# Halved normalisations, separate recurrence rounds, zero-filled tails and filler matmuls in an eight-stage kernel

## The diff under test

Six things are changed.

1. Every norm is done in two halves of four tiles, one per batch: statistics, `bn_aggr`, epsilon, the power and the multiplication each begin for batch 0 before batch 1's statistics (`ln_variance`, `ln_rstd`).
2. Where two norms follow one another (2 and 3; 6 and 7), the second's variance is worked out from the first's, as variance times the square of the first factor, in three instructions of 128 x 4 per half (`normalise_twice`); the second statistics pass is gone.
3. f0's down tail and hidden tail are filled to 128 rows with zeros (three POOL memsets between a0's Wo product and norm 1), and both halves of the down product use 128 rows. Slot transposes move to banks 0 and 1, expert outputs to banks 2 and 3. The loads behind the tail's load on SP wait for the memsets.
4. f0's gathered rows are combined between the last shared steps (after the third, fourth and sixth, and once in the closing loop), not behind them.
5. In m1, round m of the recurrence waits for K of its half alone, then for V, then for R; round 0's exponentials stand before R's sigmoids on ACT. The Wo product is split by half: the first half runs during round 1. Wck is formed before Wcr, and its relus before Wcr's sigmoids.
6. PE gets 399 matmuls without a use, bf16, 128 x 512 (`keep_busy`): 19 in front of each of eight norms' transposes (`busy_until_normalised`: four after each quarter of the input, three after the variance), 10 and 14 before m1's mixed products, 80 before the second half of Wo, 100 in f1 before `turn_slots`, 24 in a3 before the scores.

```diff
+            def keep_busy(c, n):
+                for _ in range(n):
+                    pe.matmul(bank[c].rearrange("p (a c) -> p a c", a=ST), ident_bf[:], ones_bf[:].unsqueeze(1).broadcast_to([P, ST, P]),
+                              start=True, stop=True)
+
+            def busy_until_normalised(n, c, done=None, first=0, per=1):
+                for j in range(4):
+                    if done is not None:
+                        pe.wait_ge(done, first + per * (j + 1))
+                    keep_busy(c, 4)
+                pe.wait_ge(s_var, BATCH * n + BATCH)
+                keep_busy(c, 3)
+                pe.wait_ge(s_rstd, BATCH * n + 1)
...
             def ln_rstd(n):
-                pool.wait_ge(s_var, n + 1)
-                pool.tensor_tensor(rstd[:], var_eps[:], half_neg[:], ALU.pow).then_inc(s_rstd, 1)
+                for b in range(BATCH):
+                    o = slice(b * ST, (b + 1) * ST)
+                    pool.wait_ge(s_var, BATCH * n + b + 1)
+                    root = rstd_next if n in (3, 7) else rstd
+                    pool.tensor_tensor(root[:, o], var_eps[:, o], half_neg[:, o], ALU.pow).then_inc(s_rstd, 1)
...
             ln_rstd(0)
+            pool.wait_ge(s_wo_mm, 4)
+            ch.step(pool.memset(dn0[1][:], 0.0))
+            ch.step(pool.memset(hid0[0][:, 1, :], 0.0))
+            ch.sync()
+            pool.memset(hid0[1][:, 1, :], 0.0).then_inc(s_const, 1)
...
-                        pe.matmul(o, hid0[e % 2][:, 0, at:at + n], dn0[0][:, e, :], start=True, stop=False)
-                        mm = pe.matmul(o, hid0[e % 2][0:TAIL0, 1, at:at + n], dn0[1][:, e, :], start=False, stop=True)
+                        for c in range(2):
+                            mm = pe.matmul(o, hid0[e % 2][:, c, at:at + n], dn0[c][:, e, :], start=(c == 0), stop=(c == 1))
...
-                pe.wait_ge(s_y1, 2)
-                token_major(wT1["Wo"], kk, 0, KT, s_o1_mm)
+                pe.wait_ge(s_kvr, 6)
+                for c in range(4):
+                    open_sums(c)
+                for k in range(KT):
+                    if k == KT - 1:
+                        pe.wait_ge(s_ex, 8)
+                        keep_busy(6, 80)
+                    pe.wait_ge(s_y1, k + 1)
...
+                pe.wait_ge(ex.s_weight, ex.turn)
+                keep_busy(6, 100)
                 turn_slots(0)
...
-                    dve.wait_ge(s_kvr, 6)
+                    dve.wait_ge(s_kvr, m + 1)
...
+            def normalise_twice(n, src, dst, dst_next):
+                for b in range(BATCH):
+                    o = slice(b * ST, (b + 1) * ST)
+                    dve.wait_ge(s_rstd, BATCH * n + b + 1)
+                    ch.step(dve.tensor_tensor(meanvar[:, o, 1], meanvar[:, o, 1], rstd[:, o], ALU.mult))
+                    ch.sync()
+                    ch.step(dve.tensor_tensor(meanvar[:, o, 1], meanvar[:, o, 1], rstd[:, o], ALU.mult))
+                    ch.sync()
+                    dve.tensor_scalar(var_eps[:, o], meanvar[:, o, 1], LN_EPS, None, ALU.add).then_inc(s_var, 1)
```

More of the change, by code:

```diff
@@ L325, in build @@
         xk, xv, xr = (w.take(f"m1_x{c}", [P, KT, TOK]) for c in "kvr")
-        w.at = here
-        tm = [w.take(f"m1_t{i}", [P, BATCH, SEQ]) for i in range(6)]
+        we_t = w_even.fresh()
+        tm = [we_t.take(f"m1_t{i}", [P, BATCH, SEQ]) for i in range(6)]
         w.at = here
@@ L1311, in recurrence1 @@
                 feature_major(wT1["Wr"], xr, 0, KT, s_kvr_mm)
-                pe.wait_ge(s_y1, 2)
-                token_major(wT1["Wo"], kk, 0, KT, s_o1_mm)
+                pe.wait_ge(s_kvr, 6)
[6 more added lines that the diff above has]
+                    pe.wait_ge(s_y1, k + 1)
+                    for j in range(TT):
+                        mm = pe.matmul(bank[j // 2][:, (j % 2) * DM:(j % 2 + 1) * DM], kk[:, k, j * P:(j + 1) * P], wT1["Wo"][:, k, :],
+                                       start=False, stop=True, skip_group_check=True)
+                        if k == KT - 1 and j % 2:
+                            mm.then_inc(s_o1_mm, 1)
+                busy_until_normalised(4, 6, s_x1)
                 ln_turn(4, xb, 3)
-                pe.wait_ge(s_mix, 10)
-                token_major(wT1["Wcr"], cr, 0, KT, s_cr_mm)
+                keep_busy(6, 10)
+                pe.wait_ge(s_mix, 7)
+                keep_busy(6, 4)
                 pe.wait_ge(s_mix, 8)
@@ L2397, in experts1 @@
                 for c in range(4):
-                    combine(g, c)
+                    combine(g, c).then_inc(s_res, 1)
                     dve.wait_ge(s_res, ADDED["m1"] + c + 1)
```

116 lines of the change are left out of this document (72 added, 44 removed).

## The computation

```python
def _layernorm(x, axis=-1, eps=1e-05):
    m = jnp.mean(x, axis=axis, keepdims=True)
    v = jnp.var(x, axis=axis, keepdims=True)
    return (x - m) / jnp.sqrt(v + eps)
# x is [2, 512, 256]; in order, each as x = x + stage(_layernorm(x)):
# a0  attention, 16 heads of 128
# f0  8 experts of width 176, two chosen per token, at most 320 tokens each,
#     plus one shared gated MLP of width 704
# m1  RWKV: two more layernorms inside; k, v, r products, a recurrence over the
#     tokens (step: running maximum pp, sums aa and bb, exponentials), Wo;
#     then Wck, square of relu, Wcv, times sigmoid of Wcr
# f1  8 experts of width 1024, two per token, at most 256 tokens each
# m2  a selective state-space layer; begins with a root-mean-square norm
# f2  a gated MLP with ternary weights
# a3  attention, 32 heads of 8, 8 key heads
# f3  16 experts of width 128, all computed, two weighted in
```

## Where the time went without the edit

| | |
|---|---|
| median of 3 runs | 1892.96 us (1892.46 to 1897.58) |
| the profiled execution | 1902.49 us, span 1900.7 us |
| PE busy | 1482.8 us, 78% of the span |
| DVE busy | 1064.5 us, 56% |
| ACT busy | 521.1 us, 27% |
| POOL busy | 312.7 us, 16% |
| mean granted clock of PE | 0.897 of 2.4 GHz |

### Its profile

One profiled execution on the slowest core, in us unless ns is written; L12 is line 12 of the kernel. 1 busy time (PEld: TensorE's weight loads), 2 busy tenths in 40 slices (PEclk: granted clock), 3 DMA queues, 4 the chain that ended last, 5 costly groups with the idle time before them and its releaser, 6 DMA issues. The chain is left out here.

```text
span 1900.7 us, 18674 instructions
## 1 busy us (share of the span) xinstructions
PE 1482.8 (78%) x6620; PEld 973.2 (51%) x6620; DVE 1064.5 (56%) x1862; ACT 521.1 (27%) x954; POOL 312.7 (16%) x207
## 2 busy tenths in 40 slices
PE   6899999998896704946892746746778699997999
PEld 3476666676655403535772312212257355555887
DVE  4566666613224496233444799899834577754444
ACT  0033333301110310202221233233225155553221
POOL 1000000000303001021004436536545100000000
PEclk9999999998998756967996879979988799998999
DMA  5200000403222200013433012112100034200121
GB/s 158 64 17 17 11 17 11 116 1 103 79 62 60 87 0 0 1 67 122 150 136 90 2 55 77 66 34 73 49 14 1 21 83 121 48 5 18 62 62 61
DMA packets 94417, 105.57 MB, mean 56 GB/s; under 512 B 13925, under 2 KB 78041, under 8 KB 94222
## 3 DMA queue, kind: packets, MB, share of 16 engines
q1 hardware_dynamic: 91278, 96.39, 16.7%
q0 software_dynamic: 3072, 8.30, 1.4%
HBM read 83.65 MB, written 14.81 MB: 52 GB/s over the span
## 5 line engine op out<-in xcount | busy, mean ns | idle before, releaser
L1423 PE MATMUL psum<-m_state_c,ident 128*128 128x512 f32 x256 | 129.9, 631 | 70.7 <-POOL m_state_c L947 70.7
L947 POOL TENSOR_TENSOR m_state_c<-m_state,m_c 128x1024 f32<-128x1024 f32 x64 | 150.6, 2353 | 153.7 <-DVE m_state L2475 153.7
L886 POOL TENSOR_TENSOR rstd<-var_eps,half_neg 128x8 f32<-128x8 f32 x11 | 18.1, 1649 | 930.7 <-DVE var_eps L1978 924.2
L2475 DVE TENSOR_TENSOR_SCAN m_state<-m_decay,psum 128x512 f32<-128x512 f32 x128 | 149.2, 1208 | 4.8
L2572 DVE TENSOR_REDUCE a_max_pieces<-psum 128x4 f32<-128x512 f32 (+2 forms) x176 | 108.1, 639 | 51.2 <-PE psum L1535 31.3
L1896 ACT ACTIVATE a_probT<-psum 128x512 f32<-128x512 f32 (+1 forms) x176 | 97.3, 558 | 89.2 <-PE psum L1562 85.3
L1866 ACT ACTIVATE m_decay<-m_dt,m_A 128x1024 f32<-128x1024 f32 x64 | 73.3, 1148 | 153.5 <-DVE m_state L2475 146.0
L1423 PEld LDWEIGHTS psum<-m_state_c,ident 128*128 128x128 f32 x256 | 44.5, 193 | 135.6 <-POOL m_state_c L947 103.6
L2175 DVE TENSOR_TENSOR f_h<-f_silu,psum 128x512 f32<-128x512 f32 (+1 forms) x46 | 31.4, 686 | 113.5 <-ACT f_silu L1721 90.1
L1532 PE MATMUL psum<-a_k_stack,a_q_stack 96*128 96x512 f32 (+1 forms) x176 | 84.5, 490 | 5.4 <-DMA a_k_stack<-a_k_low 5.0
L1051 PE MATMUL psum<-kT,qT 128*128 128x512 f32 (+3 forms) x256 | 85.0, 454 | 0.0
(11 more groups left out here) (397 smaller groups left out, 3093.4 us busy)
## 6 DMA issues: line engine op xcount, KB each, us to landing
f_fc<-in_L_ffn_fc_w_dram SPq DMA_DIRECT2D x16, 1024.0 KB, 7.7
m_c<-m_c_rows SPq DMA_DIRECT2D x32, 512.0 KB, 3.6
f_share<-f_share_rows SPq DMA_DIRECT2D x32, 256.0 KB, 3.2
f_out_rows<-f_out SPq DMA_DIRECT2D x16, 256.0 KB, 2.2
f_slot_rows<-f_out SPq DMA_DIRECT2D x1, 2560.0 KB, 9.7
f_rows_in<-f_slot_rows SPq DMA_DIRECT2D x10, 256.0 KB, 3.0
wq<-in_L_attn_Wq_dram SPq DMA_DIRECT2D x16, 128.0 KB, 2.2
wkv<-in_L_attn_Wk_dram SPq DMA_DIRECT2D x16, 128.0 KB, 2.2
```

The source lines that it names most:

```text
L947: pool.tensor_tensor(hc2[c][:], h2[c][:], c_wide[v][:].rearrange("p (b s) -> p b s", b=BATCH), ALU.mult).then_inc(s_hc, 1)
L1423: mm = pe.matmul(bank[2 * c + b], ident[:], hc2[c][:, b, :], start=False, stop=True, skip_group_check=True)
L2475: ins = dve.tensor_tensor_scan(h2[c][:, b], dec2[c][:, b], bank[4 + 2 * c + b], 0.0, ALU.mult, ALU.add)
```

## A guess before measuring

PE, busy 78% of the span, bounds the kernel with its work and its standstills. Gains sum to 67.0 off the profiled 1902.5 us, 1835.5; the profile lies 9.5 above the median, so 1826, range 1800 to 1860.

## On the chip

The edit saved 2.9% of the run time.

The changed kernel takes 1839.83 us (median of 4, 1839.42 to 1840.54) against 1894.27 us before (median of the 4 runs made beside it): 0.9711, interval 0.9694 to 0.9728, or 54.4 us less. The forecast was 1826, 67 less, with the range 1800 to 1860. The direction, the range and most steps held; 13 us of the gain did not come.

The account below looks back on a forecast made before the run.

Parts of the forecast that it names:

- m1: Recurrence stage: earlier round 0, split Wo, Wck first and a faster clock gain 27.5 us (18 without clock, 31 at best).
- f1: Halved norm 5 and fillers that keep the first expert at full clock gain 6.4 us (1 to 9).
- f2: ACT waits there for POOL, which starts earlier: 1.0 us gained (0 to 1.5).
- a3: Halved norm and transposes at full clock, less a margin: 2.3 us gained (1.0 to 2.7).
- f3: Halved norm and clock, passed on whole since PE's work ends the run: 2.0 us gained (1 to 3).
- f0's end: Combines leave the closing rounds, so PE's weight transposes begin earlier: 10 us gained (0 to 14).
- rival 3: At f0's end a combine blocks DVE on late gathers; 12 us of gain lost, 1838 us; chance 0.15.
- The tails: f0's down product with tails zero-filled to 128 rows: 0.097 us per matmul, twelve per expert, 7.8 us gained (0 to 9.3).
- Norm 1: Norm ahead of f0's router: halves and full-clock transposes, less 0.7 for memsets, gain 2.3 us (0 to 5.5).
- rival 1: Fillers are too sparse to hold the clock; 21.4 us of gain lost across stages, 1848 us; chance 0.22.
- Norm 0: First query needs only batch 0 and the clock is already full: 1.7 us gained (1.1 to 2.2).
- m2: Second statistics pass replaced by six small operations, plus halves, on POOL's path: 6.0 us gained (4.5 to 7).

Follow-up runs that it names:

- rounds together: The changed kernel, but m1's round 0 waits for all of K, V and R and its exponentials stand behind R's sigmoids: 1855.2 us.
- The second profile: The kernel before, profiled once more with no edit: 1895.39 us.
- four norms unfilled: The changed kernel without the fillers in front of norms 0, 3, 7 and 8: 1834.4 us.
- second passes: The changed kernel, but the second norm of each double one in m1 and m2 gets its statistics pass again: 1845.3 us.
- the filled router: Changed kernel without fillers at norms 0, 3, 7, 8, with more in m1's mixes and 14 around f0's router: 1827.07 us.
- the next profile: The version with f0's router filled, with f1's router filled the same way: 1829.2 us.

## Review

### Why the prediction was right, and where it was not

*Right in mechanism, and in size:* m1 (27.5 forecast, 26.9 measured). Its two parts came as 14.3 up to Wo behind the recurrence (13.9 forecast; 13.2 of it is lost in "rounds together") and 12.5 from there to Wcv (13.6; 3.45 of it Wo's half). In the first there is some luck: K's product was to gain 3.0 by the clock and gained 1.1 (9.96 to 8.83), while the reserve of 1.3 behind V's second copy was not needed. Also right were f1 (6.4; 5.4), the place of the fillers in front of norm 3, the cover of the 80 and the 100 (margins 0.5 to 3.5 and 0.7 to 3.7; 1.56 and 2.06), and f2, a3 and f3 to about 1. f3's 3.3 is that execution's in part: in two other profiles of the same code the stage took 2.8 to 2.9 longer.

*The step that failed: f0's end.* "PE's weight transposes can begin ... at about 606, 10 before 616.04": the 10 was counted from rows of before in which ACT and DVE had stood on "remote" for 4.43 and 3.71. The second is named in the forecast, as rival 3's argument, and was taken as part of the schedule; the first is not in it. The second profile shows that stage 6.0 shorter. Measured: 2.4 for the combines and what goes with them (8.0 with the tails' 5.6), 3.05 when they alone are moved back. The third combine, with its wait of 1.53 for gathers, also held up the first closing add by 2.7, which the forecast had only as rival 3. Together with the 3.5 ahead of the first expert the stalls are as large as the profile's 9.5 above the median; the forecast took that 9.5 off the time and still counted the 6.0 at f0's end as gain.

*The tails:* the mechanism was right, 7.8 was too much. The term priced all twelve matmuls of an expert at 0.097. Two of the six pairs keep 0.53, and the two of the 64-slot tile go from 0.57 to about 0.5, so an expert gains 0.7, not 1.1, and the eight 5.6.

*Norm 1:* 2.3 forecast, nothing came in the profile. The gain stood as far as the router (1.56). The memsets, put at 0.7, cost nothing: they ended at 451.52, as DVE finished the first variance. The term left out that the router itself could then run at half clock. Rows 2 and 3 had shown just that; rival 1 put 2 on this norm, but for its transposes. Over the nine profiles with norm 1 filled and the router unfilled, a0's last add to the first wide matmul took 14.4 to 16.8, 16.2 in the mean, against 16.8 and 16.4 before.

*Norm 0:* 1.7 forecast. From the begin of the statistics to the first query 10.45 before, 9.83 after: 0.6, and 9.5 to 11.0 in the other profiles with these fillers. The fillers there, whose place was not looked at, held PE until 13.78 while batch 0 was ready by about 11.8; without them it was 9.16 ("four norms unfilled").

*m2:* 6.0 forecast, and POOL's add came 6.7 earlier (7.14 for 13.88 behind the stage's begin). The parts were sized otherwise: the second pass is worth 4.2, not 5.5 ("second passes"; 1.86 of the 5.5 in the earlier trace rows is the wait for POOL's power, which the change still runs), and the halves more than the 1.1 set down for them. Then the out product, 14.08 before, took 15.77: the granted clock was 0.51 over 3 us of it, 1.00 before. It took 15.7 to 15.8 in seven of the twelve profiles of the changed kernel and its variants, 14.1 in the other five; what decides that was not tried.

*The clock as a whole:* rival 1 put 21 us on it. All fillers together are worth 4.7 by the medians and 3.4 by the ratios, and those in front of norm 3 cost 4.2 of what the rest brings, so their part in the clock is about 8 to 9, an estimate from these three numbers. That halved norms leave shorter gaps, and so hold the clock in places without fillers, would fit, but was not tried by itself.

### What to carry to other kernels

Before a stage's rows are priced, ask whether the profiled execution is above the median, and where: a wait that ends on no instruction of the program may belong to that execution, and a second profile of the same kernel settles it. Fillers are worth their place where PE would otherwise run sparse or idle ahead of dense work that sets the end; behind dense work, or where another engine decides, they are only in the way. A clock effect of 2 us seen in one execution has to be looked for in others before it is called a mechanism: the filled router seemed to be one, and the next profile did not repeat it.
